# Two operands of the edge ranking read from PSUM instead of SBUF, in a graph layer with a mixture of experts

### Which function is being tuned?

```python
def gnn(x, edge_src, edge_dst, w, W1, W2, W3):       # 3125 nodes, 50000 edges, D = 256
    agg = segment_sum(x[edge_dst], edge_src, num_segments=3125)
    y = agg + w * x
    h = relu(y @ W1.T)                               # 64 wide
    h = relu(h @ W2.T)                               # 32 wide
    h = relu(h @ W3.T)                               # 256 wide
    return h + x

def ffn(x, Wg, bg, W1, b1, W2, b2):                  # 8 experts, 2 for each token
    top_w, top_i = top_k(x @ Wg + bg, 2)
    ...                                              # sum of weighted experts: gelu(x @ W1 + b1) @ W2 + b2

x = x + gnn(layernorm(x), src, dst, ...)
x = x + ffn(layernorm(x), ...)
```

### What does the change do?

One bank of PSUM has unused columns. Into 26 of them VectorE writes, once, the block numbers 0 to 24 and a zero. In each ranking, the compare that makes `is_block` reads the block numbers from there, and the scan, whose second operand was `is_block` a second time, takes the zero from there, repeated along the row: max(running + is_block, 0) instead of max(running + is_block, is_block), which is the same running count.

```diff
+        ps_blocks = ps[:, 7 * BANK + 400:7 * BANK + 400 + TILES]
+        ps_zero = ps[:, 7 * BANK + 400 + TILES:7 * BANK + 401 + TILES]
...
+            def psum_consts():
+
+                dve.tensor_copy(ps_blocks, hi_iota[:, 0:TILES]).then_inc(S["ps_consts"], 1)
+                dve.memset(ps_zero, 0.0).then_inc(S["ps_consts"], 1)
+                dve.wait_ge(S["ps_consts"], 2)
...
                 sort_step(dve.tensor_tensor(is_block, bcast(at["block"], TILES),
-                                            bcast_in(hi_iota[:, 0:TILES], cols), ALU.is_equal))
+                                            bcast_in(ps_blocks, cols), ALU.is_equal))
                 dve.memset(at["running"][:, 0:1], 0.0)
-                dve.tensor_tensor_scan(running, at["is_block"], at["is_block"], 0.0, ALU.add, ALU.max).then_inc(S["scan_ok"], 1)
+                dve.tensor_tensor_scan(running, at["is_block"], ps_zero.broadcast_to([P, TILES * cols]), 0.0,
+                                       ALU.add, ALU.max).then_inc(S["scan_ok"], 1)
...
+            psum_consts()
             rank(0)
```

More of the change, by code:

```diff
@@ L251, in gnn_moe @@
             "xs_ok xnT_ps xnT_sb z_ps z32_ok z_hi z_lo z_stored wident_ok "
-            "sort_chain scan_ok ranks_ps past_ok paths_ps paths_ok ranked gap_ok pair_in perm_in perm_done sorted_ok lanes_ok "
+            "ps_consts sort_chain scan_ok ranks_ps past_ok paths_ps paths_ok ranked gap_ok pair_in perm_in perm_done sorted_ok lanes_ok "
             "dense_src_ok dense_ok dense_done hot_ok pair_done w_hi_ok w_lo_ok agg_copied u_ps h1_ok h2_ps h2_ok h3_ps x1_ok "
```

### What did one profiled run look like?

One profiled execution on the slowest core, in us unless ns is written; L12 is line 12 of the kernel. 1 busy time (PEld: TensorE's weight loads), 2 busy tenths in 40 slices (PEclk: granted clock), 3 DMA queues, 4 the chain that ended last, 5 costly groups with the idle time before them and its releaser, 6 DMA issues.

```text
span 1002.2 us, 17558 instructions
## 1 busy us (share of the span) xinstructions
PE 670.8 (67%) x3920; PEld 396.4 (40%) x3921; DVE 653.6 (65%) x1952; ACT 432.7 (43%) x1061; POOL 580.4 (58%) x557
## 2 busy tenths in 40 slices
PE   9554525633652266238665569268999999999993
PEld 8222212211220122013222238245666666666662
DVE  7879658859882799538555386855555565555551
ACT  4457607903970099301111345004444545444451
POOL 2677777778777877777777000263455454545442
PEclk9555555555555555559999577579999999999998
DMA  5211101111221022312212134416787877878773
GB/s 172 53 25 26 27 23 48 47 48 32 68 90 58 21 85 84 119 37 65 67 57 85 59 105 144 183 58 118 135 146 144 143 142 141 147 138 146 144 137 63
DMA packets 166730, 90.99 MB, mean 91 GB/s; under 512 B 133121, under 2 KB 150166, under 8 KB 166422
## 3 DMA queue, kind: packets, MB, share of 16 engines
q1 hardware_dynamic: 142822, 62.37, 25.1%
q0 software_dynamic: 23296, 27.56, 14.3%
q10 hardware_dynamic: 560, 0.47, 0.1%
HBM read 46.01 MB, written 14.97 MB: 61 GB/s over the span
## 4 chain that ended last, share of the span: by engine, by line
PE 31%; POOL 22%; DVE 14%; DMA 12%; issue 12%; ACT 7%; POOLq 0%; ACTq 0%; DVEq 0%; SPq 0%
POOL shared L428 20%; DMA out<-lanes,src_i 8%; PE ps L1245 4%; PE ps L1247 3%; PE ps L1246 3%; PE ps L1259 3%; PE ps L1261 3%; PE ps L1260 3%; ACT w_lo L915 3%; DMA shared<-z_table,dst_i 2%; DVE w_lo L643 2%; DVE w_lo L611 2%; ACT w_hi L934 2%; DVE shared L627 2%; DMA stage<-in_weights 1%
## 5 line engine op out<-in xcount | busy, mean ns | idle before, releaser
L428 POOL DMA_INDIRECT shared<-z_table,dst_i x379 | 390.3, 1030 | 139.2 <-issue 111.2
L1103 PE MATMUL ps<-shared 128*128 128x128 f16 x480 | 118.6, 277 | 177.2 <-DMA shared<-z_table,dst_i 107.7
L915 ACT ACTIVATE w_lo<-iota,w_lo 128x108 f16<-128x108 f16 (+3 forms) x360 | 130.2, 363 | 155.6 <-DVE w_lo L591 155.6
L482 POOL DMA_INDIRECT out<-lanes,src_i x56 | 95.8, 1711 | 146.6 <-ACT lanes L1004 139.7
L627 DVE TENSOR_SCALAR shared<-iota,lanes 128x128 f16<-128x128 f16 x480 | 114.5, 269 | 70.0 <-PE ps L1103 69.9
L1103 PEld LDWEIGHTS ps<-shared 128*128 x480 | 49.7, 104 | 256.6 <-issue 248.0
L1088 PE MATMUL ps<-w_lo 128*128 128x192 f16 (+3 forms) x360 | 103.3, 315 | 49.9 <-DVE w_lo L611 35.7
L927 ACT ACTIVATE w_lo<-w_lo 128x108 f16<-128x108 f16 (+3 forms) x360 | 130.6, 364 | 3.7 <-PE ps L1088 3.7
L1259 PE MATMUL ps<-w_hi,xs 128*128 x448 | 122.2, 273 | 3.7 <-DMA xs<-xs 2.8
L1261 PE MATMUL ps<-w_lo,xs 128*128 x448 | 122.2, 273 | 0.0
L1260 PE MATMUL ps<-w_hi,xs 128*128 x448 | 122.2, 273 | 0.0
(11 more groups left out here) (220 smaller groups left out, 1140.4 us busy)
## 6 DMA issues: line engine op xcount, KB each, us to landing
stage<-in_weights SPq DMA_DIRECT2D x64, 256.0 KB
shared<-z_table,dst_i POOLq DMA_INDIRECT x379, 2.4
shared<-in_b SPq DMA_DIRECT2D x1, 4096.0 KB, 12.6
out<-xs SPq DMA_DIRECT2D x5, 640.0 KB, 3.4
x_table<-shared SPq DMA_DIRECT2D x5, 640.0 KB, 3.4
xs<-in_x SPq DMA_DIRECT2D x4, 640.0 KB, 7.9
xs<-xs SPq DMA_TRANSPOSE x112, 3.2
xs<-in_b SPq DMA_DIRECT2D x1, 1024.0 KB, 4.6
```

Of the source, the lines that this page charges most:

```text
L428: pool.indirect_dma_start(out=rows, out_offset=None, in_=z_table, in_offset=bass.IndirectOffsetOnAxis(ap=dst_i[:, n:n + 1], axis=0)).then_ ...
L915: act.activation(at["gap"][:, j % GAP_RING], iota1[:, 0:PAIRS[c]], ACT.Abs, bias=at["less_pair"][:, j:j + 1]).then_inc(S["gap_ok"], 1)
L1103: pe.matmul(ps_agg[:, bass.ds(block, P)], z_ring[:, bass.ds(tile, P)], hot[:, n % HOT_RING, :], start=False, stop=False, skip_group_check= ...
```

### How long did it take before?

| | before |
|---|---|
| time, median of 3 runs | 1001.0 us (999.41 to 1005.88) |
| the profiled execution: own time; span | 1003.98 us; 1002.2 us |
| busy: TensorE (PE), VectorE (DVE), ScalarE (ACT), GpSimd (POOL) | 670.8, 653.6, 432.7, 580.4 us |
| gathers, line 428, into the ring and `shared` (379 of 392) | 390.3 us busy, 1030 ns each; 139.2 us idle before them, of it 111.2 "issue" |
| granted TensorE clock, mean | 0.735 of full speed |

### What happened to the run time?

Run time went down by 1.5%.

| | before | after |
|---|---|---|
| time, median | 1002.5 us (999.41 to 1005.88, 4 runs) | 986.6 us (984.27 to 991.05, 4 runs) |
| ratio to before | | 0.985, 95% interval 0.9817 to 0.9884 |
| the profiled execution: own time; span | 1003.98; 1002.2 us | 987.69; 985.9 us |
| the 392 gathers on GpSimd: busy time in sum | 403.2 us | 387.7 us |
| first and last gather begin at | 30.36 and 551.62 us | 32.37 and 538.03 us |

A forecast was written before the change was run, and what follows sets the result against it. GpSimd's gathers were taken to bound the kernel where the change acts. Four rankings beside gathers would give back 3.7 x 4.28 = 15.9 us; with 15.5 us carried to the end, 1001 - 15.5 = 985.5 us, range 981 to 992.

The forecast's parts named there:

- the gathers bound this part: Where the change acts, GpSimd's gathers set the time, waiting only 4.0 us for another engine; nearly all gain reaches the end.
- the compare and the scan would not get faster themselves: In VectorE's rankings, the compare stays at about 2.35 us and the scan keeps its 4.53 us.
- the longer gathers are the ones under a ranking: Gathers over 0.94 us lie under a ranking: 1.96 us under the compare, 4.20 us under the scan.
- the first ranking: The ranking that begins before the gathers; it adds at most a microsecond.
- The size: Four rankings beside gathers give back 3.7 x 4.28 = 15.9 us, scaled from the 2100-element one; 15.5 us taken off 1001.
- the extra writes: Two small writes into PSUM, made once, cost some tenths of a microsecond.
- The split of that sum: One ranking gives back (1.96 - 0.94) under the compare plus (4.20 - 0.94) under the scan, 4.28 us.
- a scan that still holds the gathers: Case in the rankings: scan only still holds gathers, leaving about 4 us gain, 997 us; within 1% got 0.12.
- The strongest way to the other side: Four scans take twice as long from PSUM, still holding gathers: 17 us more, 1018 us; slower by over 1% got 0.03.

### Why was the prediction right?

The prediction was 985.5 us in a range of 981 to 992; measured were 986.6 us.

The main cause of the gain: while VectorE's compare or scan reads both its operands from SBUF, a gather that GpSimd begins in that time waits for the operation's end, and with one operand in PSUM it doesn't. With the second operand of both in PSUM the 392 gathers together took 387.7 us instead of 403.2, 15.5 us less, and the kernel took 986.6 us instead of 1002.5. With the same constants written into SBUF instead, all else as changed, the kernel took 1003.0 us and the gather under the scan 4.20 us again (0.94 us with the change).

- That the gathers bound this part, so that what they lose or gain reaches the end: right. GpSimd waited for other engines only 3 to 4 us between its first and its last gather in both traces. With every scan run twice out of PSUM, 19.5 us more for VectorE, the kernel took 983.2 us: VectorE's rankings aren't what sets the time. In the profiled executions of six kernels the gathers' sum ran from 384.1 to 406.1 us and the time from 983.0 to 1007.6 us, in the same order, and the two stayed 597.6 to 601.5 us apart.
- That the compare and the scan would not get faster themselves: right, 2.34 and 4.53 us for 2100 elements against 2.35 and 4.53. None of the gain is VectorE's own.
- That the longer gathers are the ones under a ranking: true of the longest alone. The 392 gathers of before exceed 0.944 us each by 33 us in sum; 15.3 us of it lie under the compares and scans of four rankings and about 1 us in the first ranking. After the change 17.7 us are left; some 6 us each lie under the splitting of the weights (two tensors in SBUF) and under the one-hot matrices of the unsorted edges, 2.4 us under the rankings' next operation with both operands in SBUF.
- The size: the sum was 15.9 us for four rankings, scaled by length from one of them, and 15.5 us was carried to the end with the first ranking and the extra writes in mind. In the trace of before the four rankings' long gathers exceed 0.94 us by 15.3 us, and after the change no gather under their compares and scans takes over 0.97 us. The scaling was a little too high for the shorter ones (the ranking of 1600 elements gave 2.8 us instead of 3.3), since a gather is held for what is left of the operation when it begins. That the sum of all gathers fell by just 15.5 us is in part luck: with the constants in SBUF the same eight gathers took as long as before, and yet all 392 took 406.1 us instead of 403.2.
- The split of that sum failed, though the sum held. The prediction added, for one ranking, 1.02 us for the gather under the compare and 3.26 us for the one under the scan, and said that a scan that still holds the gathers would leave a gain of about 4 us, 997 us. With the compare alone reading PSUM the kernel took 1001.1 us, ratio 0.9994 (0.9972 to 1.0017): no gain is seen. The scan comes 0.04 us after the compare, and the gather freed from the compare is followed by one that waits for the scan that much longer, 5.21 us instead of 4.20. Where two such operations follow each other at once and the later one lasts longer, as here, the later one decides when GpSimd goes on; their holds don't add. With the scan alone reading PSUM the kernel took 988.9 us, nearly the whole gain.
- The strongest way to the other side, a scan that takes twice as long from PSUM and still holds the gathers, 1018 us: neither happened, the scan took 4.53 us and the gathers under it 0.94 us.

The Trainium skill, SBUF — State Buffer, section "Who interferes with whom", says that an operation of VectorE with two SBUF inputs contends with a GpSimd instruction that reads SBUF, and one with at most one SBUF input doesn't, outside some faster modes. This case's traces agree: 4.20 us for a gather under the scan with both in SBUF, 0.94 us with one in PSUM.

### What carries over to other kernels?

Where GpSimd issues gathers back to back and sets the time, look for gathers that are longer than the median, and for the VectorE operation that lies over them. If both its operands are in SBUF and one is a constant, the constant can be moved to PSUM; here that cost the operation nothing. Start with the last of such operations in a row: freeing only the earlier one gave nothing here, where the last was also the longest (which of the two counts wasn't separated). A line's mean against its median, times its count, is the most that all held gathers cost, and not what one change gives back: here (1030 - 944) ns x 379 is 32.6 us, and this change took 15.5 us. What one operation costs is read from the gathers that begin under it.

### What did the runs show of the hardware?

- A gather that begins just before such an operation isn't held. In the kernel before, one began at 225.47 us, 0.03 us ahead of the compare, and took 0.94 us; the next began under the compare and took 1.96 us. It was still running for 0.79 us of the scan, so once it had been let through, the scan didn't stop it, and the scan took its 4.53 us.

```profile
225.47 0.94 POOL L428 DMA_INDIRECT shared<-z_table,dst_i  x1 [0.30 <-issue]
```

- A held gather ends 0.75 to 0.83 us after the operation does (the eight under the four rankings' compares and scans in the kernel before). What one such operation costs therefore depends on where in it the next gather begins. The compare of 2100 elements cost 1.0 us in one ranking and 2.1 us in another of the same kernel (the one with only the scan in PSUM).
- One repeated zero of 4 bytes in SBUF holds a gather as long as 2100 numbers of 2 bytes do: 4.20 us in both cases.
- Two tensors in SBUF aren't the only case. After the change, gathers were still long under a VectorE operation that reads one tensor from SBUF and a number per partition (128x1600 elements, 0.63 us, 64 times): 28 gathers that began under one took 1.0 us or more. The one below ends 0.82 us after the operation, as the held ones above do. No run changed this operation, so that it holds the gather is read from the timing alone.

```profile
477.81 0.63 DVE L646 TENSOR_SCALAR z<-w_hi 128x1600 f16<-128x1600 f16 x1
477.99 1.27 POOL L430 DMA_INDIRECT shared<-z_table,dst_i  x1 [0.30 <-issue]
```
